# A selective-scan kernel: units of 64 channels by four states, with dt and u repeated over partitions by DMA

**Profiler page.** The page is one execution under the profiler, slowest core; times in us unless marked ns, Lnnn a source line. Parts: engine busy times, 40 slices in busy tenths (PEclk is TensorE's granted clock), DMA queues, the critical chain, the costliest instruction groups (busy, mean ns, idle before and its releaser), DMA issues.

```text
span 19477.4 us, 209814 instructions
## 1 busy us (share of the span) xinstructions
PE 16801.6 (86%) x52352; PEld 7112.0 (37%) x52352; DVE 16553.7 (85%) x15366; ACT 11631.1 (60%) x18543; POOL 12745.5 (65%) x5892
## 2 busy tenths in 40 slices
PE   8899989999899998999899998999989998777766
PEld 5333333333333333333333333333333333222222
DVE  0799989999899998999899998999989998899964
ACT  1566656666566665666566665666656665666631
POOL 0577767777677776777677776777767776777730
PEclk8899989999899998999899998999989998899975
DMA  3100010000100001000100001000010001000025
GB/s 116 40 32 32 32 30 31 32 32 32 30 32 32 32 32 30 32 32 33 32 31 32 32 32 30 32 32 32 31 31 32 32 32 26 5 5 5 5 99 198
DMA packets 368334, 717.96 MB, mean 37 GB/s; under 512 B 82829, under 2 KB 83827, under 8 KB 350596
## 3 DMA queue, kind: packets, MB, share of 16 engines
q1 hardware_dynamic: 358852, 647.88, 10.1%
q10 hardware_dynamic: 9216, 67.11, 0.8%
HBM read 562.82 MB, written 152.12 MB: 37 GB/s over the span
## 4 chain that ended last, share of the span: by engine, by line
PE 57%; DVE 16%; issue 15%; DMA 4%; ACT 4%; POOL 4%; DVEq 1%; SPq 0%; POOLq 0%; ACTq 0%
PE banks L441 25%; PE banks L354 11%; DVE banks L910 9%; PE banks L419 4%; DVE h_mem L918 4%; PE banks L427 4%; PE banks L432 3%; POOL weighted L1048 3%; DMA windows_mem<-g_scr 3%; PE banks L448 2%; PE banks L376 2%; PE banks L349 1%; DVE yt L927 1%; PE banks L367 1%; PE banks L365 1%
## 5 line engine op out<-in xcount | busy, mean ns | idle before, releaser
L1048 POOL TENSOR_TENSOR weighted<-h_mem,c_sb 128x1024 f32<-128x1024 f32 x4096 | 9688.9, 2369 | 5013.5 <-PE banks L441 3937.9
L918 DVE TENSOR_TENSOR_SCAN h_mem<-decay_mem,h_mem,banks 128x512 f32<-128x512 f32 x8192 | 10042.1, 1268 | 145.6
L441 PE MATMUL banks<-weighted,ident 128*128 128x512 f32 x16384 | 8201.5, 624 | 203.8 <-DVE yt L927 156.6
L910 DVE TENSOR_TENSOR banks<-u,banks 128x1024 f32<-128x1024 f32 x4096 | 4979.5, 1216 | 1026.7 <-PE banks L427 977.7
L670 ACT ACTIVATE decay_mem<-dt,A 128x512 f32<-128x512 f32 x8192 | 5403.1, 714 | 58.2 <-POOL dt L1072 58.2
L677 ACT ACTIVATE c_sb<-banks 128x512 f32<-128x512 f32 x4096 | 2445.6, 597 | 4492.7 <-PE banks L432 4482.2
L441 PEld LDWEIGHTS banks<-weighted,ident 128*128 128x128 f32 x16384 | 3245.3, 200 | 3105.0 <-issue 2225.0
L427 PE MATMUL banks<-parts,onehot 96*128 96x512 bf16 x4096 | 1648.6, 403 | 1040.2 <-DVE h_mem L918 1006.7
L354 PE MATMUL banks<-windows_mem,w_taps 128*32 128x512 f32 (+3 forms) x12288 | 2314.8, 577 | 0.0
L432 PE MATMUL banks<-parts,onehot 96*128 96x512 bf16 x4096 | 1631.5, 398 | 17.7 <-ACT c_sb L677 17.7
L427 PEld LDWEIGHTS banks<-parts,onehot 96*128 96x128 bf16 x4096 | 462.6, 113 | 3186.3 <-DVE h_mem L918 2183.1
(11 more groups left out here) (121 smaller groups left out, 13023.4 us busy)
## 6 DMA issues: line engine op xcount, KB each, us to landing
windows_mem<-in_x SPq DMA_DIRECT2D x256, 1792.0 KB, 7.1
xr_scr<-xr SPq DMA_DIRECT2D x256, 256.0 KB, 2.0
h_mem<-xr_scr SPq DMA_DIRECT2D x64, 1024.0 KB
out<-h_mem ACTq DMA_DIRECT2D x64, 1024.0 KB, 9.3
g_in<-g_tok SPq DMA_DIRECT2D x256, 59.5 KB, 2.6
g_tok<-q_feat SPq DMA_DIRECT2D x8, 1088.0 KB
g_scr<-g SPq DMA_DIRECT2D x256, 34.0 KB
decay_mem<-g_scr SPq DMA_DIRECT2D x32, 136.0 KB
```

Source lines behind the costliest of these rows:

```text
L441: last = nc.tensor.matmul(y_ps[h], ident[:, :], weighted[:, n % WRING, h, :], start=n == 0, stop=n == S - 1)
L910: nc.vector.tensor_tensor(unit_ps[n % 2], u[:, par, :, :], b_ps[n % 2][:, None, :].broadcast_to([128, HALVES, CH]), ALU.mult) \
L918: nc.vector.tensor_tensor_scan(h[:, n, half, :], decay[:, n % DRING, half, :], unit_ps[n % 2][:, half, :], h[:, n, half, CH - 1:CH], ALU.m ...
L1048: nc.gpsimd.tensor_tensor(weighted[:, n % WRING, :, :], h[:, n, :, :], c_sb[:, n % CRING, None, :].broadcast_to([128, HALVES, CH]), ALU.mu ...
```

**Old kernel.**

| what | value |
|---|---|
| median of 3 runs | 19,485.16 us |
| the profiled execution, and its span | 19,479.18 us, 19,477.4 us |
| granted TensorE clock, mean | 0.91 |
| PE busy | 16,801.6 us (86%) |
| VectorE (DVE) busy | 16,553.7 us (85%) |
| ScalarE (ACT) busy | 11,631.1 us (60%) |
| GpSimd (POOL) busy | 12,745.5 us (65%) |
| DMA moved | 717.96 MB |

**Reference program.**

```python
dt = jax.nn.softplus(dtr @ dt_proj_w.T + dt_proj_b)
A = -jnp.exp(A_log)
dA = jnp.exp(dt[..., None] * A)[0]
dBx = (dt[..., None] * Bm[:, :, None, :] * xm[..., None])[0]

def step(h, inp):
    dA_t, dBx_t, C_t = inp
    h = dA_t * h + dBx_t
    return (h, h @ C_t)
h0 = jnp.zeros((D_INNER, D_STATE), xf.dtype)
_, ys = jax.lax.scan(step, h0, (dA, dBx, Cm[0]))
y = ys[None] + Dp * xm
y = y * jax.nn.silu(z)
return y @ out_proj_w.T
```

**Change tried.** A unit is now a group of four states g by 64 channels p: partition 4c + s holds state s of channels 2c and 2c + 1 of the 64. dt and u go to DRAM and are read back with each row repeated over four partitions (`dt4`, `u4`). One spread of B and of C then serves the four units of a group: 4 of each in a tile. B and C share two PSUM banks (C is copied out, then B takes the same bank), and the product that is scanned has one PSUM buffer where it had two. The states live in a ring of four units, each tile's output shifted by 511 columns against the last one's, so that the last column of each group stays for the next tile. The sum over the states is one of 64 columns for each pair and channel parity, two units at a time. The work between the units stands at earlier unit numbers.

```diff
-CRING = 4
-WRING = 2
+WRING = 4
+GS = 4
+GROUPS = S // GS
+PAIRS = DI // 64
+HCOLS = 2 * CH + GROUPS - 2
...
-        h = h_mem[:, :].rearrange("c (n h t) -> c n h t", n=S, h=HALVES)
-        decay_mem = sb("decay_mem", [128, DRING * HALVES * CH])
-        decay = decay_mem[:, :].rearrange("c (k h t) -> c k h t", k=DRING, h=HALVES)
-        weighted = sb("weighted", [128, WRING, HALVES, CH])
+        h_mem = sb("h_mem", [128, WRING * 2 * HCOLS])
+        h_ring = h_mem[:, :].rearrange("c (k i t) -> c k i t", k=WRING, i=2)
+        decay_mem = sb("decay_mem", [128, DRING * 2 * CH])
+        decay = decay_mem[:, :].rearrange("c (k i t) -> c k i t", k=DRING, i=2)
+        weighted = sb("weighted", [128, WRING, 2, CH])
+        spread_mem = sb("spread_mem", [128, 2 * PAIRS * 2 * CH])
+        spread = spread_mem[:, :].rearrange("c (a p i t) -> c a p i t", a=2, p=PAIRS, i=2)
+        dt4, u4 = spread[:, 0, :, :, :], spread[:, 1, :, :, :]
+        def states(par, n):
+            first = GROUPS - 1 - n // PAIRS + (CH - 1 if par else 0)
+            return h_ring[:, n % WRING, :, first:first + CH]
...
-        b_ps = [banks[:, 0, :], banks[:, 2, :]]
-        unit_ps = [banks[:, 1::-1, :], banks[:, 1:3, :]]
-        c_ps = banks[:, 3, :]
+        unit_ps = banks[:, 0:2, :]
+        bc_ps = [banks[:, 2, :], banks[:, 3, :]]
...
+            def store_dt(f):
+                sync.wait_ge(s["dt_ready"], after(f))
+                sync.dma_start(dt_scr.rearrange("(h p) t -> p h t", h=HALVES), dt[:, :, :]).then_inc(dt_stored, 16)
+                sync.wait_ge(dt_stored, f * 16 + 32)
+                sync.sem_inc(dt_kept, 1)
+            def store_u(f):
+                sync.wait_ge(s["u_ready"], after(f))
+                sync.dma_start(u_scr.rearrange("(h p) t -> p h t", h=HALVES), u[:, :, :]).then_inc(u_stored, 16)
+                sync.wait_ge(u_stored, f * 16 + 32)
+                sync.sem_inc(u_kept, 1)
+            def pair_rows(scr, p):
+                at = scr[64 * p:64 * p + 1, :]
+                return bass.AP(at.tensor, at.offset, [[2 * CH, 32], [0, GS], [1, 2 * CH]])
+            def spread_dt(f, p):
+                sync.wait_ge(s["decay_ready"], after(f * S - PAIRS + p))
+                sync.dma_start(dt4[:, p, :, :].rearrange("c i t -> c (i t)"), pair_rows(dt_scr, p)).then_inc(dt_spread[p], 16)
+            def spread_u(f, p):
+                sync.wait_ge(s["mixed"], after(f * S - PAIRS + p))
+                sync.dma_start(u4[:, p, :, :].rearrange("c i t -> c (i t)"), pair_rows(u_scr, p)).then_inc(u_spread[p], 16)
...
-            def spread_b(q, n, par):
-                if n == 0:
+            def spread_b(q, g, par):
+                if g == 0:
                     pe.wait_ge(s["parts_ready"], after(q))
-                pe.wait_ge(s["scanned"], after((q * S + n) * 2 - 3))
-                nc.tensor.matmul(b_ps[n % 2], onehot[:, n:n + 1].broadcast_to([BC3, 128]), parts[:, par, :],
+                pe.wait_ge(s["mixed"], after((q * GROUPS + g) * PAIRS - PAIRS - 1))
+                pe.wait_ge(s["c_ready"], after(q * GROUPS + g))
+                nc.tensor.matmul(bc_ps[g % 2], onehot[:, g, :], parts[:, par, :],
                                  start=True, stop=True).then_inc(s["b_done"], 1)
-            def spread_c(q, n, par):
-                pe.wait_ge(s["c_ready"], after(q * S + (n - 1)))
-                nc.tensor.matmul(c_ps, onehot[:, S + n:S + n + 1].broadcast_to([BC3, 128]), parts[:, par, :],
+            def spread_c(q, g, par):
+                if g == 0:
+                    pe.wait_ge(s["parts_ready"], after(q))
+                pe.wait_ge(s["mixed"], after((q * GROUPS + g) * PAIRS - PAIRS - 1))
+                nc.tensor.matmul(bc_ps[g % 2], onehot[:, GROUPS + g, :], parts[:, par, :],
                                  start=True, stop=True).then_inc(s["c_done"], 1)
-            def sum_unit(q, n):
-                pe.wait_ge(s["multiplied"], after(q * S + n))
-                if n == 0:
+            def sum_units(q, m):
+                g, h = m // 2, m % 2
+                pe.wait_ge(s["multiplied"], after(q * S + 2 * m + 1))
+                if m == 0:
                     pe.wait_ge(s["y_taken"], after(q * 2 - 1))
-                for h in range(HALVES):
-                    last = nc.tensor.matmul(y_ps[h], ident[:, :], weighted[:, n % WRING, h, :],
-                                            start=n == 0, stop=n == S - 1)
+                for i in range(2):
+                    for k in range(2):
+                        last = nc.tensor.matmul(y_ps[h][64 * k:64 * k + 64, :], pick[:, i, :],
+                                                weighted[:, (2 * m + k) % WRING, i, :], start=g == 0 and i == 0,
+                                                stop=g == GROUPS - 1 and i == 1)
                 last.then_inc(s["summed"], 1)
...
-                        if n < S - 1:
-                            spread_b(q, n + 1, par)
-                            spread_c(q, n + 1, par)
-                        elif ahead:
-                            spread_b(f, 0, 1 - par)
-                            spread_c(f, 0, 1 - par)
-                        if n >= 2:
-                            sum_unit(q, n - 2)
-                        elif prev:
-                            sum_unit(q - 1, S - 2 + n)
+                        if n % 2 == 1 and n >= 3:
+                            sum_units(q, (n - 3) // 2)
+                        if n == 1 and prev:
+                            sum_units(q - 1, 7)
+                        if n % 4 == 2:
+                            g = n // 4 + 1
+                            if g < GROUPS:
+                                spread_c(q, g, par)
+                            elif ahead:
+                                spread_c(f, 0, 1 - par)
+                        if n % 4 == 3:
+                            g = n // 4 + 1
+                            if g < GROUPS:
+                                spread_b(q, g, par)
+                            elif ahead:
+                                spread_b(f, 0, 1 - par)
                         if n == 0 and ahead:
+                            if layer0:
+                                pe.wait_ge(s["relu_done"], after(c - 1))
                             if prev:
                                 pe.wait_ge(s["xr_ready"], after(q - 2))
-                            if layer0:
-                                pe.wait_ge(s["relu_done"], after(c - 1))
                             features(f, 1 - par, (f - (1 - par)) * 8 + 16)
-                        if layer0 and n in (1, 5):
+                        if layer0 and n in (0, 4):
                             keys_and_xt(c, (c - par) * 8 + 16, par, n // 4)
-                        if n == 3:
-                            pe.wait_ge(s["c_ready"], after(q * S + (n + 1)))
+                        if n == 1:
+                            pe.wait_ge(s["mixed"], after(q * S - 1))
                             if ahead:
                                 pe.wait_ge(s["g_copied"], after(f))
                                 project_x(f, 1 - par, 0)
...
                                 pe.wait_ge(s["x_ready"], after(f * 2 + 1))
                             project_z(q, par, 1)
                             pe.wait_ge(s["z_ready"], after(q * 2 + 1))
+                            if ahead:
+                                project_dbl(f, 1 - par)
                         if n == 4 and ahead:
-                            project_dbl(f, 1 - par)
-                        if n == 6 and ahead:
                             project_dt(f, 0)
                             project_dt(f, 1)
-                        if n == 7 and prev:
+                        if n == 6 and prev:
                             if ahead:
                                 pe.wait_ge(s["sp_lin"], after(f * 2 + 1))
                             project_out(q - 1)
                         if layer0 and n in TAPS_AT:
-                            if n == 9:
+                            if n == 8:
                                 if prev:
                                     pe.wait_ge(s["xr_ready"], after(q - 1))
                                 elif ahead:
                                     pe.wait_ge(s["sp_lin"], after(f * 2 + 1))
                             convolve(c, par, *TAPS_AT[n])
-                        if layer0 and n == 14:
+                        if layer0 and n == 13:
                             key_sums(c)
...
-            def decays(q, n, par):
-                if n == 0:
-                    act.wait_ge(s["dt_ready"], after(q))
+            def decays(q, n):
+                g, p = n // PAIRS, n % PAIRS
+                if g == 0:
+                    act.wait_ge(dt_spread[p], q * 16 + 32)
                 act.wait_ge(s["scanned"], after((q * S + n) * 2 - (2 * DRING - 1)))
-                for h in range(HALVES):
-                    last = nc.scalar.activation(decay[:, n % DRING, h, :], dt[:, par, h, :], ACT.Exp,
```

(146 more changed lines are left out.)

76 lines of the change are left out of this document (41 added, 35 removed).

**Forecast.** VectorE was taken to bound the kernel where the change acts. Waits of 1,330 us saved, less 490 (unit buffer), 250 (softplus) and 80 (DRAM trip), gave 510 us; forecast 18,900 us, range 18,450 to 19,300.

**Outcome.** Change in run time: +8.1%.

The changed kernel takes 21,062.3 us (median of 4 runs, 21,060.42 to 21,072.23) against 19,478.03 us (median of 4 runs): a ratio of 1.0813, 95% interval [1.0794, 1.0832]. It is slower by 1,584 us, where a gain was forecast. The profiled execution has a span of 21,069.7 us, and the mean granted TensorE clock is 0.764 of full speed where it was 0.91.

The account below looks back on a forecast made before the run.

Parts of the forecast that it names:

- VectorE's wait ahead of the residue: VectorE waiting for ScalarE, 1.38 us a tile, about 350 us: expected to go nearly whole with projections two units earlier.
- the sum: Predicted net gain on VectorE's path: 1,330 - 490 - 250 - 80 = 510 us.
- The spreads of B and C: TensorE's spreads fall from 32 to 8 a tile; the mix's 977.7 us wait for B goes nearly whole.
- The single unit buffer: On VectorE, each mix waits for the second scan's end: about 0.12 us on 4,096 units, 490 us lost.
- Softplus: Four units instead of five between VectorE's last residue and its maximum: estimated loss 1 us a tile, 250 us.
- copies of dt and u: Round trip through DRAM: hidden in the loop, not at the eight image starts, about 80 us lost.
- summing: TensorE's 8,201.5 us of summing should fall to near half with 64 columns in alternating halves; off the path.
- The stated way to end slower: Idler TensorE gets a lower clock, projections and softplus stretch, VectorE waits 4 us more a tile: about 19,900 us; slower 0.11.
- The late copies of dt: In the slower case, the other place where VectorE might wait the 4 us more a tile.

**Why the prediction was wrong.**

The forecast was a gain of about 510 us; the measurement is a loss of 1,584 us. The step that failed is the one that let VectorE's wait ahead of the residue (its first step on the next tile's x_proj products) go nearly whole because the projections stand two units earlier; that wait nearly tripled.

**The main cause.** The change put the silu of the next tile's x in the same unit as the gate of the tile before (D times x plus the summed y, on VectorE), and the silu overwrites the buffer that the gate reads. The silu then waited 3.77 us for the gate, and the silu of z behind it had a second buffer, silu(z), that GpSimd's multiplication right after the gate still read. From the gate to the residue ran a serial chain of 12.7 us over ScalarE and TensorE, with two units of 3.74 us on VectorE beside it. Some 3.7 us of the chain are TensorE's lower clock: its z projection and its x_proj products took 3.78 and 3.74 us there, and 1.98 and 1.88 us before. VectorE's wait went from 1.38 to 5.18 us a tile, 530.9 to 1,435.7 us in all. With the x kept in a copy for the gate and two buffers for silu(z), in otherwise the same order, the waiting fell to 319.3 us, over half of it at image starts, and the kernel took 19,965.3 us instead of 21,062.3 us: 1,097 of the 1,584 us. The prediction counted units between steps and did not ask which step frees the buffer that a moved step writes. Before, the silu stood two units behind the gate and found the buffer free.

**The second cause, which the sum left out.** The maximum of the softplus on VectorE now begins in the same moment as a weighing (the product of states and C) on GpSimd, and went from 1.68 to 3.13 us, or 372 us in all. With that weighing ordered behind the maximum it took 1.22 us and the kernel 20,545.1 us, 517 us less; this is more than the change had added, as the kernel before had a part of the collision too. Both operations read two tensors in SBUF; the mix, with one operand in PSUM, keeps its 1.21 to 1.23 us beside the weighings. The Trainium skill, page "SBUF — State Buffer", section "Who interferes with whom", states that a VectorE instruction with two SBUF inputs contends with a GpSimd instruction that reads SBUF, and that issue order decides who blocks. The trace agrees: the weighing began at 9073.56 and the maximum at 9073.63, and the 3.20 us of the maximum are, to within 0.2 us, the 2.1 us left of a weighing of about 2.2 us and the 1.23 us that it takes by itself.

**With both repairs** the kernel took 19,487.5 us, a ratio of 1.0005 [0.9996, 1.0015] to the kernel before: they take back 1,575 of the 1,584 us. The rest of the change is level, but not free of cost. The repaired kernel has gains over the kernel before: its maximum is 0.46 us shorter (118 us in all), its residue waits 401.3 us instead of 530.9 us, and its mix waits 701.8 us for B instead of 977.7 us. They are eaten by longer units (some 250 us, an estimate worked out below), by 165.0 us of waiting for u where it was 41.1 us, and by 286.3 us ahead of the maximum where it was 122.3 us. The lower clock goes with what waiting is left: outside the image starts, all of the residue's 223 us fall in the 135 tiles whose x_proj products took 3.3 us or more, and none in the 121 others.

**The spreads of B and C.** That their wait would vanish was too much: it fell from 977.7 to 609.6 us, a gain of 368 us. B is now spread once for four units, but into a bank from which ScalarE has to copy C first, and at unit 8, counted from 0, that copy stands behind the softplus (the mix waits 1.57 us there). The residue's wait and this one were to give 1,330 us together; they gave 368 us and took 905 us.

**The single unit buffer.** The prediction had each mix wait for the scan before it, 0.12 us on 4,096 units or 490 us. The mechanism was right, the count was not. Uninterrupted units come every 3.74 us (mixes at 9038.09 and 9041.83) instead of 3.61 us, but only 1,952 of the 4,096 follow directly on another unit. Where another VectorE operation stands between, the mix starts ahead of that one's end, as it did before (9038.09 against 9037.99 + 0.19). 0.13 us on 1,952 units is some 250 us, an estimate; no second buffer was tried in the changed kernel. Put into the kernel before by itself, the wait cost 223 us, with units of 3.84 us and 165 us less waiting of the mix and the gate.

**Softplus, copies of dt and u, summing.** One unit less for the softplus was put at 1 us a tile, 250 us; the maximum waits 0.90 us in a tile near 9,050 us and 308.3 us in all, 186 us more than before. The trip of dt and u through DRAM was to cost 80 us at the image starts and nothing in the loop: the mix waits 161.4 us for u where it waited 41.1 us before, some 20 us at each image start, and between 9,000 and 10,000 us neither VectorE nor ScalarE waits for a copy of dt or u. The summing of two units takes eight instructions and 1.94 us at the full clock, where four for one unit took 1.88 us: halved, as the prediction had read it from the overlapping products of the convolution, and off the path; at the lower mean clock the busy time of the sums still fell from 8,201.5 to 5,255.2 us. The Trainium skill, page "TensorEngine Tiling (Array Packing)", section "Overview" (theoretical speedup), gives a theoretical speedup of up to 2x where one dimension is at most 64. The trace agrees: with 64 output columns twice the instructions took 1.94 us instead of 1.88 us.

**The stated way to end slower.** It named a lower TensorE clock that stretches the projections, and 4 us more of VectorE's waiting a tile. The size came out, 3.8 us a tile, and the mechanism is a part of the cause, not the larger one. The granted clock fell from 0.91 to 0.764. Filling TensorE's idle time with repeated projections saved 315 us; both projections ran at the full clock in only half of the tiles then, and in these the chain took 9.1 us instead of 12.65 us. With the buffers free the chain took 8.8 us in the tiles where both projections still ran slow. What this rival did not have is the wait for the gate's buffers. The late copies of dt, which it named too, show no wait inside an image, between 9,000 and 10,000 us.

**What to carry to other kernels.**

When a step is moved earlier, list what it overwrites and who still reads that, not only what it needs: a freed unit of time is worth nothing if the new place lies behind the reader of its buffer, and a wait that is removed there can show the next one behind it. Look also at what starts on the other engines in the moment at which the moved step starts: here a VectorE operation with two SBUF operands and a GpSimd operation that reads SBUF were better ordered one behind the other, by 517 us. Fewer instructions on an engine that does not set the pace need not save time; on TensorE they went here with a lower granted clock, and four instructions of the serial chain took 3.78 us instead of 1.98 us. And count the units that pay a cost before multiplying by all of them: here under half did.

**What the runs showed of the hardware beyond what was expected.**

The maximum and the weighing did not share: 1.23 us became 3.20 us, and the two weighings beside it 5.31 us. The granted clock changed inside a tile with what TensorE did shortly before: the same four instructions of the z projection took 3.78 us behind 5.41 us of idling (granted clock 0.50), 1.98 us behind 1.00 us (1.00), and 1.99 us behind repeated work (1.00), which are its two levels of 1.2 and 2.4 GHz. The idling just ahead is not all of it: the four instructions of the x_proj products stood behind 0.69 us of idling both in the changed kernel, where they took 3.74 us (0.50), and behind the repeated work, where they took 1.96 us (1.00). GpSimd's weighing, the same product over 128x1024 elements, takes about 2.19 us alone after the change (2,242 ns on the page's mean) and took 2.36 us before; no run told why.
